# Two attention branches with output projection on one core: the x loads and the result store issued from ACT's DMA queue

**Profile.** How to read it: one execution, slowest core, us unless ns; L and a number is a source line. 1 busy time by engine, 2 the same in 40 slices (tenths; PEclk the granted TensorE clock), 3 DMA queues, 4 the chain that set the end, 5 groups by cost and what they waited for, 6 DMA issues and landing times.

```text
span 565.6 us, 11046 instructions
## 1 busy us (share of the span) xinstructions
PE 498.2 (88%) x3460; PEld 462.9 (82%) x3460; DVE 348.7 (62%) x739; ACT 294.7 (52%) x585; POOL 293.2 (52%) x253
## 2 busy tenths in 40 slices
PE   7999598799989898989898989898989989795847
PEld 5574576699889897979898989898989979794847
DVE  0454167658567776758685858685867677483451
ACT  0330276738466665647473838383746565363620
POOL 2442346946547473827474647474655656271711
PEclk9999699899989999989998999999898999797678
DMA  8965945345647474755656565746474848365232
GB/s 259 324 178 127 267 103 134 100 109 148 169 112 184 130 180 131 169 144 142 169 128 155 135 157 139 164 138 146 121 179 112 189 121 181 83 135 134 60 79 82
DMA packets 71927, 83.65 MB, mean 148 GB/s; under 512 B 5919, under 2 KB 59683, under 8 KB 71907
## 3 DMA queue, kind: packets, MB, share of 16 engines
q1 hardware_dynamic: 71907, 83.39, 57.6%
HBM read 30.68 MB, written 9.44 MB: 71 GB/s over the span
## 4 chain that ended last, share of the span: by engine, by line
PE 33%; SPq 28%; DMA 17%; issue 7%; DVE 6%; ACT 4%; POOL 3%; ACTq 0%; DVEq 0%; POOLq 0%
SPq L307 15%; PE q_bank L472 14%; DMA q_pack<-q_lo 7%; PE o_bank L583 7%; DMA q_pack<-rows 6%; SPq L296 5%; PE v_bank L529 4%; PE s_bank L517 3%; SPq L331 2%; DVE r_pair L1086 2%; DMA raw_q<-in_wq 2%; PE q_bank L491 2%; ACT p_hi L907 2%; SPq L417 1%; PE o_bank L544 1%
## 5 line engine op out<-in xcount | busy, mean ns | idle before, releaser
L794 POOL TENSOR_TENSOR p_lo<-p_raw,p_hi 128x512 fp32r<-128x512 f32 x128 | 165.0, 1290 | 205.2 <-ACT p_hi L907 205.1
L472 PE MATMUL q_bank<-x_hi,wq_hi 128*117 128x256 f32 (+1 forms) x400 | 120.1, 302 | 1.2 <-POOL wq_lo L816 0.6
L472 PE MATMUL q_bank<-x_hi,wq_lo 128*117 128x256 f32 (+1 forms) x400 | 114.2, 293 | 0.0
L906 ACT ACTIVATE p_raw<-s_bank 128x512 f32<-128x512 f32 x128 | 76.4, 597 | 72.5 <-PE s_bank L517 37.3
L1072 DVE TENSOR_TENSOR o_raw<-v_bank,o_raw 36x512 f32<-36x512 f32 x128 | 86.1, 691 | 37.4 <-ACT o_raw L916 35.3
L1059 DVE TENSOR_REDUCE neg_max<-q_bank 128x3 f32<-128x360 f32 (+1 forms) x160 | 88.4, 553 | 29.8 <-PE q_bank L495 15.3
L583 PE MATMUL o_bank<-wo_hi,ot_hi 128*128 128x288 f32 x310 | 96.3, 311 | 7.9 <-POOL ot_lo L802 4.4
L472 PE MATMUL q_bank<-x_lo,wq_hi 128*117 128x256 f32 (+1 forms) x320 | 94.4, 295 | 0.0
L583 PE MATMUL o_bank<-wo_lo,ot_hi 128*128 128x288 f32 x310 | 91.4, 300 | 0.0
L916 ACT COPY o_raw<-v_bank 46x512 f32<-46x512 f32 x128 | 73.6, 576 | 27.1 <-PE v_bank L529 25.6
L517 PE MATMUL s_bank<-q_pack,k_pack 112*128 112x256 f32 x256 | 53.4, 304 | 36.7 <-issue 20.2
(11 more groups left out here) (110 smaller groups left out, 889.3 us busy)
## 6 DMA issues: line engine op xcount, KB each, us to landing
q_pack<-q_hi SPq DMA_DIRECT2D x96, 180.0 KB
resid<-in_x SPq DMA_DIRECT2D x16, 576.0 KB, 4.0
q_pack<-q_lo SPq DMA_DIRECT2D x48, 180.0 KB
out<-resid SPq DMA_DIRECT2D x15, 576.0 KB, 6.6
x_raw<-in_xt SPq DMA_DIRECT2D x16, 512.0 KB, 5.4
o_all<-o_raw SPq DMA_DIRECT2D x64, 128.0 KB
o_all<-o_raw SPq DMA_DIRECT2D x48, 64.0 KB
x_raw<-in_xt SPq DMA_DIRECT2D x32, 64.0 KB, 3.8
```

What stands on the lines that cost most here:

```text
L472: mm = pe.matmul(bank[0:m, 0:TOK], w[0:k, kk, at:at + m], x[0:k, kk, :], start=(n == 0), stop=(n == len(terms) - 1))
L794: nc.gpsimd.tensor_tensor(p_lo[:, k % RING], p_raw[:, k % RING], p_hi[:, k % RING], ALU.subtract).then_inc(plo_rdy, 1)
L906: nc.scalar.activation(p_raw[:, k % RING], s_bank[k % 2][:], ACT.Exp, scale=SCALE)
```

**Starting point.**

| | before |
|---|---|
| median of 3 runs (lowest, highest) | 571.55 us (569.33, 575.36) |
| the profiled execution: time, span | 567.41 us, 565.6 us |
| busy PE, weight load, DVE, ACT, POOL | 88%, 82%, 62%, 52%, 52% of the span |
| chain that ended last, by engine | PE 33%, SPq 28%, DMA 17%, issue 7%, DVE 6%, ACT 4%, POOL 3% |
| its largest lines | SPq L307 15%, PE q_bank L472 14%, DMA q_pack<-q_lo 7%, PE o_bank L583 7%, DMA q_pack<-rows 6% |
| DMA queue q1 (all of it issued by SP) | 83.39 MB, 57.6% of 16 engines |
| mean granted TensorE clock | 0.94 |

**Computes.**

```python
def ref(hidden_states, encoder_hidden_states, Wq, Wk, Wv, Wo, Wk_vip, Wv_vip, Wo_vip):
    end_pos = seq - NUM_VIP
    enc = encoder_hidden_states[:, :end_pos, :]
    vip = encoder_hidden_states[:, end_pos:, :]
    q = _heads(lin(hidden_states, Wq), HEADS)
    k = _heads(lin(enc, Wk), HEADS);      v = _heads(lin(enc, Wv), HEADS)
    kv = _heads(lin(vip, Wk_vip), HEADS); vv = _heads(lin(vip, Wv_vip), HEADS)
    out = _sdpa(q, k, v).transpose(0, 2, 1, 3).reshape(b, sq, d)
    vip_out = _sdpa(q, kv, vv).transpose(0, 2, 1, 3).reshape(b, sq, d)
    return lin(out, Wo) + lin(vip_out, Wo_vip) + hidden_states
```

**Patch.** The functions load_x (three DMAs: 512 KB, and 64 KB twice) and store (one DMA of 576 KB) move from SP's program to ACT's. ACT issues the load of unit u+2 behind the second pair of exponentials of unit u, and the store of unit u-1 as the last thing of the pass over u. The two loads before the loop, load_x(0, 0) and load_x(0, 1), and the four stores of the last unit stay on SP, as do all other DMAs.

```diff
@@ block.sync, unit @@
                 more = not (last and b == 1)
-                if not last:
-                    sp.wait_ge(xlo_rdy, XPARTS * (u + 2))
-                    load_x(j + 1, b)
                 if more:
                     pack_last(nj, nb)
...
                 bring_tails(j, b)
-                if has_last(j, b):
-                    store(*last_unit(j, b))
@@ block.scalar @@
+            def load_x(j, b):
+                act.wait_ge(xlo_rdy, XPARTS * (BATCHES * j + b))
+                src = x_src[BATCHES * j + b] if isinstance(j, int) else x_src[bass.ds(BATCHES * j + b, 1)].rearrange("o c n -> (o c) n")
+                act.dma_start(x_raw[:, 0:FULL, :], src[0:FULL * P].rearrange("(c p) n -> p c n", p=P)).then_inc(x_in, 16)
+                for half in range(2):
+                    act.dma_start(x_raw[half * REST:(half + 1) * REST, FULL, :], src[FULL * P:D]).then_inc(x_in, 16)
+
+            def store(j, b):
+                act.wait_ge(y_rdy, 4 * (BATCHES * j + b + 1))
+                dst = y_dst[b, j] if isinstance(j, int) else y_dst[b, bass.ds(j, 1)].rearrange("o p t e -> (o p) t e")
+                act.dma_start(dst, resid[:]).then_inc(y_out, 16)
@@ block.scalar, unit @@
                 exponentials(j, b, 1)
+                if not last:
+                    load_x(j + 1, b)
                 second_weights(1)
                 if before:
                     split_inverse(*last_unit(j, b))
...
                 keep(j, b, 7)
                 first_weights(1, 1)
+                if before:
+                    store(*last_unit(j, b))
```

More of the change, by code:

```diff
@@ L352, in load_residual @@
                 sp.dma_start(resid[:], src).then_inc(res_in, 16)
[L354 to L357, removed]
             def unit(j, b, last):
```

**Effect.** Change in run time: +0.68%.

| | before | after |
|---|---|---|
| median (lowest, highest), 11 runs each | 572.14 us (569.33, 575.83) | 574.93 us (572.45, 579.93) |
| ratio, 95% interval | | 1.0068 (1.0041 to 1.0096) |
| the profiled execution: time, span | 567.41 us, 565.6 us | 574.47 us, 572.7 us |
| mean granted TensorE clock | 0.94 | 0.946 |

The change makes the kernel slower by 0.7%, about 4 us. Ratios are taken over fast executions alone and are not those of the medians, which here give 1.0049. The spans differ by 7.1 us, which is more than the kernels differ: the profiled execution of before lies 4.7 us under the median of its runs, that of after 0.5 us under its own.

What follows compares the result with a forecast made beforehand. The prediction took a loop between TensorE and ACT through the r_pair copy as the bound: 571.5 + 28 (loads) + 2 (store) = about 601 us; predicted 600 us, 8 in 10 between 578 and 622 us.

Steps and rivals of the forecast that it cites:

- That the kernel gets slower, through a late r_pair copy: On ACT, the three x issues go between the exponentials and the r_pair copy; slower by over 1% had chance 0.85.
- the loss of the whole change would stay within 1%: Whole kernel: a time within 1% of the kernel before, given chance 0.09.
- That taking four issues from the sync engine gives almost nothing: The issues lie just ahead of the sync engine's 77.6 us idle for q_lo, so removal gives almost nothing.
- The price of the load's issues: Three x issues a load on ACT: 1.4 to 2.9 us, over 14 loads 20 to 41 us, about 28.
- Most of it on the chain: Everything behind the issues in the unit hangs on ACT, so most of their 20 to 41 us was expected on the chain.
- The sum: Whole kernel: 571.5 us before, plus 28 for the loads and 2 for the store, about 601 us.
- TensorE run without a gap behind the inverse: In each pass, TensorE was said to run without a gap once the softmax sums are inverted.
- The store, "0 to 0.5 us a unit": At the end of ACT's unit, where ACT waits anyway for packed queries: 0 to 0.5 us a unit, at most 7 us.
- The way to the other side, a gain of 10 us: Cheap issues hide in ACT's gaps or packing ends 0.7 us sooner a unit: 561 us; faster by over 1% 0.06.

**Why the prediction was wrong in size.**

The main cause: the three x issues stand in ACT's program just ahead of the copy of the inverted softmax sums to the tile r_pair. VectorE's subtraction follows that copy, and TensorE's matmuls that spread the inverse over the heads wait for both; their wait grew from 4.4 to 17.1 us. With the same loads issued on ACT one instruction later, behind that copy, the kernel took 0.9957 (0.9917 to 0.9997) of the time before, where the change took 1.0068 (1.0041 to 1.0096). The loss is smaller than predicted first of all because half of the delay, 11.1 of 22.3 us, fell into a wait that VectorE's subtraction had been in anyway.

- **That the kernel gets slower, through a late r_pair copy: right.** The chain after shows the issues ahead of the copy, and with the load alone on ACT the ratio was 1.0131 (1.0070 to 1.0192). That the loss of the whole change would stay within 1% had been given a chance of 0.09.
- **That taking four issues from the sync engine gives almost nothing: right as far as its idle time goes.** Its wait for q_lo grew from 77.6 to 130.2 us.
- **The price of the load's issues, about 2 us a load and 28 us for 14 loads: a little high.** The copy started 1.7 us later on average, in 13 units, 22.3 us in all. This miss is the smaller one.
- **"Most of it on the chain": this step failed.** The sum took VectorE's subtraction behind the copy, 1.35 us in the chain, for work. Only 0.42 us of it is; the other 0.93 us it waited for a GpSimd subtraction (p_lo) that had begun 0.2 us earlier. A later copy finds GpSimd done: in 12 of the 13 units the subtraction fell to 0.42 us, and 11.1 of the 22.3 us vanish there. A stall of 0.96 us on ACT in that place, with no DMA moved, left the time at 0.9999 (0.9948 to 1.0049), while the subtraction fell to 0.47 us.
- **What got past the subtraction was not all lost either, which the sum left out.** It had TensorE run without a gap behind the inverse; but in the trace of before TensorE waited 36.8 us ahead of the scores, at the end of the passes, for packed queries. In the profile after, the wait for r_pair grew by 12.7 us and those waits shrank by 7.3 us in the same stretch. A stall of 1.94 us in place of the issues cost about 7.8 us (ratio 1.0135, 1.0060 to 1.0210) with 14.7 us more at r_pair, but there the scores' waits shrank by only 1.9 us. So the runs show that a part of the delay past the subtraction doesn't reach the end; what takes it up, and what makes the scores' waits shrink, stays open.
- **The store, "0 to 0.5 us a unit": not found as a cost.** Its issue took 0.40 us on ACT, and with the store alone on ACT the ratio was 0.9957 (0.9912 to 1.0002), with TensorE's waits ahead of the scores at 36.6 us against 36.8 us: no harm to the packing shows. If it gains, that would be the distance between 1.0131 for the load alone and 1.0068 for both, but these intervals overlap.
- **The way to the other side, a gain of 10 us: not seen.** It reckoned with a packing queue rid of 1.1 MB a unit; the moved DMAs carry 512 + 2 x 64 + 576 KB, 1.2 MB. Nothing in the sum hangs on it.

The Trainium skill, in "SBUF — State Buffer", section "Who interferes with whom", says that a VectorE instruction with two inputs in SBUF contends with a GpSimd instruction that reads SBUF. It describes the shared ports as an exclusive lock: who comes first holds them for the whole instruction, and the other is blocked. By that rule the subtraction of two SBUF tiles would stand still until p_lo is through. The traces agree: 0.2 us behind the start of p_lo the subtraction took 1.34 us, 1.1 us behind it 0.47 us, and both ended 0.3 us behind p_lo's end; with p_lo over it took 0.41 us.

**What to carry to other kernels.**

A long instruction on the chain can be a wait in disguise: compare its time with that of the same instruction elsewhere in the trace, and look at what GpSimd runs beside it, before adding a delay ahead of it to a sum. When DMA issues go to a computing engine, what matters is which instruction of that engine they stand in front of; here one place further down made the difference between 0.7% lost and none. Don't carry the price of an issue from one place to another: the same 512 KB load took 1.74 us of SP at the median behind the store, and 0.40 us of the same engine once the store had been moved away.

**What was not expected of the hardware.**

- What a DMA issue took of its engine changed with what that engine had issued just before. On SP, the 512 KB load took 1.64 to 2.33 us in the 12 units in which it followed the 576 KB store, and 0.39 to 0.87 us in the same units once the store alone had been moved to ACT; the 64 KB load behind it then took 1.41 to 1.98 us, where it had taken 0.56 to 1.06 us. On ACT the three took 0.40, 1.02 and 0.73 us on average. What holds an issue up isn't settled by these runs.
- A VectorE subtraction of 32 x 256 took 0.42 us alone and 1.35 us when it began 0.2 us behind a 1.28 us GpSimd subtraction. Begun 0.2 or 1.1 us behind that subtraction's start, it ended 0.3 us behind its end.
